# A gated state-space layer: the second batch's off-diagonal products ahead of its diagonal products, and the fourth fill of a tile in one piece

### What does this kernel compute?

```python
proj = hidden_states @ in_proj_w.T                 # gate, hs|B|C, dt
...
X = (hs * dt[..., None]).reshape(b, nchunk, CH, H, P)
M = Gm * Lmat.transpose(0, 2, 3, 4, 1)
Y_diag = jnp.einsum('bclsh,bcshp->bclhp', M, X)              # diagonal products
states = jnp.einsum('bclhn,bclhp->bchpn', B_decay, X)        # state products
new_states = jnp.einsum('bzjh,bzhpn->bjhpn', decay_chunk, states)   # carried from chunk to chunk
prev_states = new_states[:, :-1]
Y_off = jnp.einsum('bclhn,bchpn->bclhp', Cc, prev_states) * sdo[..., None]   # off-diagonal products
y = (Y_diag + Y_off).reshape(b, L, H, P) + D_res
xg = scan_out * jax.nn.silu(gate)
```

### What does the change do?

In the program of TensorE, for all tiles but the last, `off(t, q, 1)` stands ahead of `diag(t, q, 1)`; and the fourth fill, which had its first two slices of the contraction ahead of `off(t, q, 1)` and the last two behind it, is issued in one piece behind the diagonal products. The programs of the other engines, the waits inside each call and all operands are as they were.

```diff
                         turn_y(t, q, 0)
                         states(t, q, 1)
+                        off(t, q, 1)
                         diag(t, q, 1)
                         if more2:
-                            fill(t + 1, slot, 1, 1, range(2))
-                        off(t, q, 1)
-                        if more2:
-                            fill(t + 1, slot, 1, 1, range(2, KT))
+                            fill(t + 1, slot, 1, 1)
                         turn_y(t, q, 1)
```

### What does the profiler show before the change?

The page is one execution under the profiler, slowest core; times in us unless marked ns, Lnnn a source line. Parts: engine busy times, 40 slices in busy tenths (PEclk is TensorE's granted clock), DMA queues, the critical chain, the costliest instruction groups (busy, mean ns, idle before and its releaser), DMA issues. The chain is left out here.

```text
span 1782.8 us, 28192 instructions
## 1 busy us (share of the span) xinstructions
PE 1738.1 (97%) x10540; PEld 1447.9 (81%) x10540; DVE 1325.8 (74%) x2324; ACT 1031.8 (58%) x1428; POOL 550.8 (31%) x444
## 2 busy tenths in 40 slices
PE   5899999999999999999999999999999799999999
PEld 4678788888888888888888888888887688888887
DVE  5888676766767767677676776767766798888896
ACT  3444566656666566666666666666665554444442
POOL 4512143343443434434344343433433100000000
PEclk8999999999999999999999999999999999999999
DMA  3021112112111121121111212112122643343321
GB/s 127 1 101 38 36 49 62 60 55 68 49 60 62 55 68 49 55 68 55 63 54 55 67 55 67 50 55 68 51 66 89 212 143 142 142 142 142 142 95 48
DMA packets 57318, 136.72 MB, mean 77 GB/s; under 512 B 5216, under 2 KB 8416, under 8 KB 55008
## 3 DMA queue, kind: packets, MB, share of 16 engines
q1 hardware_dynamic: 57184, 134.93, 22.2%
HBM read 96.37 MB, written 38.54 MB: 76 GB/s over the span
## 5 line engine op out<-in xcount | busy, mean ns | idle before, releaser
L59 PE MATMUL bank<-x_hi,w_hi 128*128 128x512 f32 x1152 | 486.7, 422 | 2.3 <-DVE hs L531 2.3
L60 PE MATMUL bank<-x_lo,w_hi 128*128 128x512 f32 x1152 | 456.1, 396 | 0.0
L61 PE MATMUL bank<-x_hi,w_lo 128*128 128x512 f32 x1152 | 455.6, 395 | 0.0
L531 DVE SCALAR_TENSOR_TENSOR hs<-bank,par_tile,hs 128x511 f32<-128x511 f32 (+2 forms) x384 | 286.9, 747 | 13.8 <-ACT hs L523 4.7
L1090 POOL TENSOR_TENSOR xw<-xd,to_end 128x384 f32<-128x384 f32 x128 | 164.1, 1282 | 394.8 <-DVE xd L983 394.8
L990 DVE TENSOR_TENSOR em<-em,cb 128x1024 f32<-128x1024 f32 x128 | 156.2, 1221 | 169.6 <-ACT em L916 169.6
L1098 POOL TENSOR_TENSOR yg<-yg,gate 128x512 f32<-128x512 f32 x128 | 165.6, 1294 | 316.6 <-DVE yg L1031 316.6
L61 PEld LDWEIGHTS bank<-x_hi,w_lo 128*128 128x128 f32 x1152 | 217.9, 189 | 53.0
L59 PEld LDWEIGHTS bank<-x_hi,w_hi 128*128 128x128 f32 x1152 | 218.0, 189 | 51.9 <-issue 10.8
L60 PEld LDWEIGHTS bank<-x_lo,w_hi 128*128 128x128 f32 x1152 | 218.5, 190 | 36.5
L961 ACT ACTIVATE gate<-bank 128x512 f32<-128x512 f32 x126 | 75.2, 597 | 282.2 <-PE bank L61 282.2
(11 more groups left out here) (181 smaller groups left out, 3166.4 us busy)
## 6 DMA issues: line engine op xcount, KB each, us to landing
w_raw<-w_pairs SPq DMA_DIRECT2D x72, 512.0 KB, 3.8
gated<-yg SPq DMA_DIRECT2D x128, 256.0 KB, 2.2
g_raw<-gated SPq DMA_DIRECT2D x15, 2048.0 KB, 8.1
cb<-w_out SPq DMA_DIRECT2D x16, 1024.0 KB, 6.9
xt<-x SPq DMA_DIRECT2D x4, 512.0 KB, 5.3
x_plus_ffn<-cb SPq DMA_DIRECT2D x8, 256.0 KB, 2.1
acc<-x_plus_ffn SPq DMA_DIRECT2D x1, 2048.0 KB, 10.8
out<-acc SPq DMA_DIRECT2D x8, 256.0 KB, 2.0
```

What stands on the lines that cost most here:

```text
L59: pe.matmul(out, a_hi, b_hi, start=first, stop=False)
L60: pe.matmul(out, a_hi, b_lo, start=False, stop=False)
L61: return pe.matmul(out, a_lo, b_hi, start=False, stop=last)
L531: dve.scalar_tensor_tensor(dst[:, back:], bank[:, 0:SEQ - back], now[:, TAPS - 1 - back:TAPS - back], dst[:, back:], ALU.mult, ALU.add).th ...
```

### What were the times without the change?

| | |
|---|---|
| time, median of 3 runs | 1783.79 us (1782.21 to 1784.05) |
| the profiled execution | 1784.49 us, its span 1782.8 us |
| granted TensorE clock, mean of the span | 0.991 |
| TensorE (PE) busy | 97% |
| VectorE (DVE) busy | 74% |
| ScalarE (ACT) busy | 58% |
| GpSimd (POOL) busy | 31% |

### What happened to the run time?

The changed kernel takes 1890.43 us (median of 4 runs, 1889.97 to 1892.64). The ratio to the kernel before is 1.06 (95% interval 1.0581 to 1.0618): 106.5 us slower than the 1783.92 us that the kernel before took in the 4 runs beside it. The span of the profiled execution grew from 1782.8 to 1888.9 us, by 106.1.

What follows compares the result with a forecast made beforehand. The prediction took TensorE to bound the kernel: an uncovered carry wait of about 1.4 us, plus 0.3, less 0.1, made 1.6 us a tile, 101 us over 63 tiles. It forecast 1885 us, range 1868 to 1901.

Steps and rivals of the forecast that it cites:

- That TensorE sets the time and pays every wait in full: Whole kernel: TensorE is busy 97% of the span, so each wait the change gives it costs its full length per tile.
- The size of the wait: Second batch, before the off-diagonal products: TensorE stands about 1.4 us a tile, from about 805.6 to the carry's end at 806.98.
- What comes behind the wait: From carry's end to the turn: 4.6 us of work, plus about 0.3 for late first weights, minus about 0.1 for the fill.
- The sum: Turn starts at about 811.8 instead of 810.18: 1.6 us a tile, times 63 tiles 101 us, giving 1885 us.
- The other side: Moved off-diagonal products do not wait for the carry; only the fill's restart is saved, 62 times 0.1 us: 1778 us; faster had chance 0.02.

### Why was the prediction right?

**The main cause.** The off-diagonal products need the state products of their own batch, copied by ScalarE and carried by VectorE, and that chain takes 2.22 us from the start of the state products. The kernel before filled the time with the diagonal products and half a projection fill; the changed kernel fills it with nothing. TensorE, which little else had held up in the loop, waits for the carry in each of 63 tiles: 91.7 us in all, of 106.5 us measured. Four further runs bear it out:

| what was run | us | against the kernel before |
|---|---|---|
| the kernel before, in two sets of runs | 1783.92 and 1784.35 | 1 |
| the change | 1890.43 | 1.06 |
| diagonal products put back in front, the fill in one piece | 1813.82 | 1.0164 |
| off-diagonal products in front, half the fill ahead of them | 1803.26 | 1.0103 |
| the change, with two more operations in the carry | 1925.76 | 1.079 |
| the kernel before, with the same two more operations | 1784.54 | 1.0002 |

Half a fill put back as cover gives 87 of the 106.5 us back with the order of the products as changed. The same longer carry costs 35.3 us where the carry is uncovered and nothing where it is covered.

**That TensorE sets the time and pays every wait in full** was right. The tiles take 107.3 us more, while the busy time of VectorE, ScalarE and GpSimd stayed within 2 us.

**The size of the wait**, 1.4 us a tile from the end of the state products to the end of the carry at its old distance, was right: the trace shows 1.39 us. It could be read from the kernel before because nothing that the carry needs moved.

**What comes behind the wait** was charged with about 0.3 us more, because the first weights of the off-diagonal products would no longer load under a long matmul, and 0.1 less for the fill in one piece. The size was nearly right. Measured were 0.06 us from the carry's end to the first weight load, 0.27 for the off-diagonal products (0.86 us instead of 0.59) and 0.08 less for the fill in one piece: 0.25 net where 0.2 was charged. The reason given covers only a part of it, and that the size came out is partly luck. The same products behind a wait but ahead of a fill took 0.70 us, so the late weights cost 0.11 us at most. The rest comes with the diagonal products that now follow: in the last tile of the kernel before, which has that order with no wait, the group takes 0.85 us. Why the diagonal products start later behind it than a fill does is open. The weights that load early in the kernel before:

```profile
807.88 0.87 PEld L849 LDWEIGHTS bank<-prev,c_ch 128*128 128x128 f32 x6
```

The Trainium skill, "TensorE: Matmul & The Clock Gate", section "Step-by-step: what each phase is for", says that TensorE can pull weight loads ahead of matmuls in flight, while the matmuls stay in program order. The traces agree: in the kernel before, with a fill ahead, the first weights of the off-diagonal products load at 807.88 and the matmuls start at 808.11 us; in the changed kernel, behind the wait, both start at 859.12.

**The sum** was 1.6 us a tile, 101 us and 1885 us. From the state products to the turn a tile took 1.65 us more (7.01 against 5.36), and 63 times that is 104 us. Most of the 2.5 us up to the measured 106.5 lie in single tiles: in the first the wait is 2.37 us and in one late tile 4.91, where ScalarE had waited 4.57 us for the weights of a later tile ahead of its part of the chain. The kernel before has a wait of 2.32 us at a fill of the corresponding tile, so not all of the 4.91 is the change's.

**The other side**, 1778 us if the off-diagonal products waited for something other than the carry, did not come. They do need one thing more, VectorE's addition of the first batch's off-diagonal part, but in the changed kernel it ends at 858.00 us, 1.1 ahead of the carry (859.06). The second start of the fill that the change saves is real, 0.08 us a tile, and some seventeen times smaller than the wait.

**Where the expectations for the runs missed**: with the off-diagonal products in front and half the fill ahead of them, the fill's 1.50 us looked long enough to cover the 1.46 us of standstill, and 1784 to 1792 us were expected; the run took 1803.26. The standstill was covered, but the off-diagonal products still cost 0.27 us more in every tile, at most 0.11 for weights that load late and the rest with the order of the products. With the diagonal products back in front and the fill in one piece 1822 us were expected and 1813.82 measured, in good part because all 0.27 us had been charged where 0.11 applied. With the longer carry in the changed kernel 1921 us were expected and 1925.76 measured: the waits grew by 23.1 us and not by 31, and a lower clock, which had not been reckoned with, added about 12.

### What carries over to other kernels?

On a saturated in-order engine, the distance between a producer and the consumer that comes back through other engines is a budget: here 2.2 us for matmul, copy and four small vector operations. Read it from the start of the producer to the end of the last hop in the trace, and add up what still stands between the two calls after the move; the shortfall (1.46 us) times the count of tiles (63) gave 92 of the 106.5 us, and the rest is what the small groups behind the wait cost in their new places. To hide the last of it, cover has to reach the moment at which the first weights would load, here 0.23 us ahead of the first matmul; that was worth at most 0.11 us a tile. A fill that is split around a product costs 0.08 us for the second start; here undoing the split alone made the kernel 29.5 us slower.

### What did the runs show of the hardware?

Waits of TensorE can cost more than their own length. In the changed kernel, with a wait of 1.4 us in nearly every tile, the granted clock stayed at full speed from 217.9 to 1466 us. The changed kernel with two more vector operations in the carry has waits of about 1.77 us in tiles of about 20.7 us, and there the clock fell to 0.50 (1.2 GHz) at seven places between 230 and 1470 us, for about 3.4 us each time and each time just behind the wait. In one of these tiles the twelve matmuls of the fill took 4.07 us (816.39 to 820.46) instead of 2.90, and the diagonal products 1.38 instead of 1.03. At about 1.7 us each the seven places make 12 us, which with the 23.1 us of longer waits is 35 of the 35.3 us. The length of the wait alone does not decide it: most tiles with 1.77 us kept the full clock, and in the first tile the clock fell behind a wait of 2.06 us where the changed kernel's 2.37 us left it as it was.

The off-diagonal products, three matmuls in six records, took 0.59 us between two fills, 0.70 behind a wait and ahead of a fill, 0.85 ahead of the diagonal products with no wait, and 0.86 behind a wait and ahead of the diagonal products. What a small group costs depends on its neighbours on both sides.
